# A two-layer block on eight cores: attention's transpose copies move to VectorE, and the first mixer's elementwise work is spread over GpSimd and second buffers

**Profiler page.** How to read it: one execution, slowest core, us unless ns; L and a number is a source line. 1 busy time by engine, 2 the same in 40 slices (tenths; PEclk the granted TensorE clock), 3 DMA queues, 4 the chain that set the end, 5 groups by cost and what they waited for, 6 DMA issues and landing times.

```text
span 13737.3 us, 93316 instructions; the slowest of 8 cores (13688.6 to 13737.3 us)
## 1 busy us (share of the span) xinstructions
PE 7147.1 (52%) x27218; PEld 2725.2 (20%) x27218; DVE 4714.2 (34%) x6638; ACT 2995.4 (22%) x4432; POOL 363.8 (3%) x675
## 2 busy tenths in 40 slices
PE   2232232322344445445555555455556878878787
PEld 1110111111111111112122122121122323323233
DVE  4545545455433334433333333433342010010100
ACT  1111211112110101043434433434421000010100
POOL 0000000000000000000000000000001000010100
PEclk6565565555666777655555555555568999989899
DMA  1000000000113122222222222121115656656565
GB/s 21 0 25 0 7 19 0 19 7 0 48 46 92 28 77 59 74 71 67 70 66 69 70 66 66 71 67 67 68 64 102 127 103 122 126 102 128 102 123 112
DMA packets 276161, 876.64 MB, mean 64 GB/s; under 512 B 51430, under 2 KB 52506, under 8 KB 238426
## 3 DMA queue, kind: packets, MB, share of 16 engines
q0 software_dynamic: 112576, 399.47, 16.7%
q1 hardware_dynamic: 163098, 471.20, 10.3%
HBM read 1068.23 MB, written 201.33 MB: 92 GB/s over the span
## 4 chain that ended last, share of the span: by engine, by line
PE 35%; DVE 27%; DMA 15%; issue 11%; ACT 11%; DVEq 1%; ACTq 0%; SPq 0%; POOLq 0%; POOL 0%
PE pspool L375 4%; DVE a_mrow L809 4%; DVE a_yc L805 4%; PE pspool L393 4%; PE pspool L1238 4%; DMA f_wbuf<-h2Tt 3%; DMA f_wbuf<-h1Tt 3%; PE pspool L849 3%; ACT a_ptb L842 3%; DMA q_sbc<-sT 3%; PE pspool L219 3%; PE pspool L559 2%; ACT a_relw L781 2%; PE pspool L224 2%; PE pspool L800 2%
## 5 line engine op out<-in xcount | busy, mean ns | idle before, releaser
L1238 PE MATMUL pspool<-g_sqt,g_o 128*4 128x128 f32 x2048 | 477.2, 412 | 1558.1 <-ACT g_sqt L1232 1558.1
L805 DVE TENSOR_TENSOR a_yc<-pspool,a_rpe 128x512 f32<-128x512 f32 x1024 | 708.4, 692 | 1674.4 <-PE pspool L800 1355.9
L834 PE MATMUL pspool<-a_ident,a_praw 128*128 128x128 bf16 x4096 | 563.2, 304 | 1325.9 <-ACT a_ptb L842 1302.5
L375 PE MATMUL pspool<-f_t,f_wbuf 128*128 128x512 bf16 x4096 | 955.5, 395 | 145.0 <-DMA f_wbuf<-h1Tt 121.6
L393 PE MATMUL pspool<-f_t,f_wbuf 128*128 128x512 bf16 x4096 | 910.6, 381 | 143.4 <-DMA f_wbuf<-h2Tt 119.8
L816 ACT ACTIVATE a_praw<-a_yc,a_mrow 128x2048 bf16<-128x2048 f32 x256 | 512.3, 2001 | 1559.5 <-DVE a_mrow L812 1559.5
L416 DVE TENSOR_SCALAR f_y<-pspool,f_s3c 128x512 f32<-128x512 f32 x32 | 24.0, 751 | 2396.0 <-PE pspool L411 2396.0
L781 ACT CAST a_relw<-pspool 128x512 bf16<-128x512 f32 (+1 forms) x1280 | 666.6, 521 | 469.1 <-PE pspool L775 392.9
L775 PE MATMUL pspool<-a_tab,a_qp 64*128 64x512 bf16 (+1 forms) x1280 | 577.5, 490 | 326.5 <-ACT a_relw L781 308.8
L800 PE MATMUL pspool<-a_kp,a_qp 64*128 64x512 bf16 x1024 | 527.1, 564 | 308.6 <-DVE a_yc L805 259.6
L834 PEld LDWEIGHTS pspool<-a_ident,a_praw 128*128 128x128 bf16 x4096 | 370.4, 132 | 1554.8 <-issue 1554.8
(11 more groups left out here) (254 smaller groups left out, 8261.7 us busy)
## 6 DMA issues: line engine op xcount, KB each, us to landing
reld<-a_relw SPq DMA_DIRECT2D x256, 544.0 KB, 2.7
a_rpe<-reld SPq DMA_DIRECT2D x256, 512.0 KB, 3.4
f_wbuf<-h1Tt POOLq DMA_DIRECT2D x128, 1024.0 KB, 8.4
f_wbuf<-h2Tt POOLq DMA_DIRECT2D x128, 1024.0 KB, 8.4
f_wbuf<-w1Tt POOLq DMA_DIRECT2D x128, 256.0 KB, 5.0
f_wbuf<-w2Tt POOLq DMA_DIRECT2D x128, 256.0 KB, 5.0
f_wbuf<-w3Tt POOLq DMA_DIRECT2D x32, 1024.0 KB, 8.2
hdram<-q_yc SPq DMA_DIRECT2D x12, 2048.0 KB, 7.6
```

The source lines that it names most:

```text
L375: P.op("tensor", lambda e, g=g, wb=wb, bk_=bk_: e.matmul(out=ps_mm[bk_], lhsT=wb[:, g, :], rhs=t1[:, g, :], start=(g == 0), stop=(g == NH ...
L805: P.op("vector", lambda e, js=js, pi=pi, b=b, sf=sf: e.tensor_tensor(out=sf[:, js * 512:(js + 1) * 512], in0=P.psb(b), in1=rpe[:, pi, js * ...
L834: P.op("tensor", lambda e, kc=kc, pi=pi, tb=tb: e.matmul(out=P.pspool[:, tb, (kc % 4) * 128:(kc % 4) * 128 + 128], lhsT=praw[:, pi, kc * 1 ...
L1238: P.op("tensor", lambda e, sub=sub, first=first, last=last: e.matmul(out=P.pspool[0:4, 7, sub * 128:(sub + 1) * 128], lhsT=o32[:], rhs=sqt ...
```

**Timings so far.**

| | before |
|---|---|
| time, median of 2 runs | 13761.25 us (13756.06 to 13766.44) |
| profiled execution: its own time | 13738.36 us |
| profiled execution: span of the slowest core | 13737.3 us |
| PE (TensorE matmuls) busy | 7147.1 us, 52% |
| DVE (VectorE) busy | 4714.2 us, 34% |
| ACT (ScalarE) busy | 2995.4 us, 22% |
| POOL (GpSimd) busy | 363.8 us, 3% |
| granted TensorE clock, share of full speed, mean of the core | 0.675 |

**Computes.**

```python
# first sublayer, K=32 heads of H=32 channels, M=4 angles
z = causal_conv4(x @ in_proj_w) + conv_b
x_val, x_gate, s_raw = z[..., :D], silu(z[..., D:2*D]), z[..., -K:]
p = exp(clip(score_scale * s_raw, -20, 20))
phi = x_val[..., None] * theta
poly = w[0] + w[1] * x5 - w[2] * x5**2            # x5 = x_val[..., None]
re_m, im_m = poly * cos(phi), poly * sin(phi)
num_re, num_im, den = cumsum over time of (p_w * re_m, p_w * im_m, p_w)   # p_w = p * time_weight
re, im = num_re / max(den, 1e-4), num_im / max(den, 1e-4)
rs = rsqrt((sum(re**2) + sum(im**2)) / (2*H*M) + 1e-5)
y = (re * rs * norm @ W_re + im * rs * norm @ W_im) * x_gate @ out_proj_w

# third sublayer, 16 heads of 64 channels, S = 2048
scores = q @ k.T * scale
rel = q @ table.T                                 # then shifted row by row
attn = softmax(scores + shifted(rel))
y = (attn @ v) @ wo.T + bo
```

**Change tried.** In the attention, the copy of four transposed tiles from PSUM to `ptb4` is recorded for VectorE and no longer for ScalarE. In the mixer, `scr` and `sqt` get two slices each, and the angles alternate between two sets of slices of `tmp`, each with its own name. The squares go to `tmp` slices 3 and 7. The wrap of the phase is recorded for GpSimd, with the fused multiply and add written as two operations, and so are the first three operations of the polynomial. Their number falls on VectorE and rises on GpSimd; the order of recording is as before.

```diff
-                        P.op("scalar", lambda e, g4=g4, icq=icq, tb=tb: e.copy(
+                        P.op("vector", lambda e, g4=g4, icq=icq, tb=tb: e.tensor_copy(
                             out=ptb4[:, 4 * g4:4 * g4 + 4, icq * 128:icq * 128 + 128],
...
-    scr = P.sbuf("g_scr", [128, TCC], F32)
-    sqt = P.sbuf("g_sqt", [128, TCC], F32)
+    scr = P.sbuf("g_scr", [128, 2, TCC], F32)
+    sqt = P.sbuf("g_sqt", [128, 2, TCC], F32)
...
-                dst, dstk = scr, "g_scr"
-                dsl = (slice(0, nrow), slice(0, TCC))
+                dst, dstk = scr, f"g_scr{ct % 2}"
+                dsl = (slice(0, nrow), ct % 2, slice(0, TCC))
...
         for g in range(NT):
+            gp = g % 2
+            sck = f"g_scr{gp}"
...
-            P.op("vector", lambda e, g=g: e.tensor_scalar(
-                out=scr[:], in0=z2c[:, g, :], scalar1=wcols[:, 3:4],
+            P.op("gpsimd", lambda e, g=g, gp=gp: e.tensor_scalar(
+                out=scr[:, gp, :], in0=z2c[:, g, :], scalar1=wcols[:, 3:4],
...
+            P.op("gpsimd", lambda e, g=g, gp=gp: e.tensor_mul(
+                out=scr[:, gp, :], in0=scr[:, gp, :], in1=z2c[:, g, :]),
...
+            P.op("gpsimd", lambda e, gp=gp: e.tensor_scalar(
+                out=scr[:, gp, :], in0=scr[:, gp, :], scalar1=wcols[:, 0:1],
...
             for m in range(4):
+                mp = m % 2
+                tk = f"g_tmpA{mp}"
+                sqk = f"g_sqt{mp}"
+                t0, t1, t2 = 4 * mp + 0, 4 * mp + 1, 4 * mp + 2
+                sq = sqt[:, mp, :]
+                P.op("vector", lambda e, g=g, m=m, sq=sq: e.tensor_scalar(
+                    out=sq, in0=z2c[:, g, :], scalar1=thc[:, m, g:g + 1],
...
+                P.op("gpsimd", lambda e, sq=sq, t2=t2: e.tensor_scalar(
+                    out=tmp[:, t2, :], in0=sq, scalar1=PI, scalar2=None,
+                    op0=ALU.is_gt), reads=[sqk], writes=[tk])
+                P.op("gpsimd", lambda e, sq=sq, t1=t1: e.tensor_scalar(
+                    out=tmp[:, t1, :], in0=sq, scalar1=-PI, scalar2=None,
+                    op0=ALU.is_lt), reads=[sqk], writes=[tk])
+                P.op("gpsimd", lambda e, t1=t1, t2=t2: e.tensor_sub(
+                    out=tmp[:, t2, :], in0=tmp[:, t2, :], in1=tmp[:, t1, :]),
+                    reads=[tk], writes=[tk])
-                P.op("vector", lambda e: e.scalar_tensor_tensor(
-                    out=tmp[:, 1, :], in0=tmp[:, 2, :], scalar=-2 * PI,
-                    in1=sqt[:], op0=ALU.mult, op1=ALU.add),
+                P.op("gpsimd", lambda e, t1=t1, t2=t2: e.tensor_scalar(
+                    out=tmp[:, t1, :], in0=tmp[:, t2, :], scalar1=-2 * PI,
+                    scalar2=None, op0=ALU.mult),
+                    reads=[tk], writes=[tk])
+                P.op("gpsimd", lambda e, sq=sq, t1=t1: e.tensor_add(
+                    out=tmp[:, t1, :], in0=tmp[:, t1, :], in1=sq),
+                    reads=[tk, sqk], writes=[tk])
+                P.op("gpsimd", lambda e, t1=t1: e.tensor_scalar(
+                    out=tmp[:, t1, :], in0=tmp[:, t1, :], scalar1=PI,
                     scalar2=-PI, op0=ALU.min, op1=ALU.max),
...
+                    sqs = (3, 7)[ri]
+                    P.op("scalar", lambda e, m=m, ri=ri, sqs=sqs: e.activation(
+                        out=tmp[:, sqs, :], in_=numf[:, 2 * m + ri, :], func=AF.Square),
+                        reads=["g_numf"], writes=[f"g_sqb{ri}"])
```

More of the change, by code:

```diff
@@ L1132, in build_l0attn @@
                 P.op("scalar", lambda e, ct=ct: e.activation(
-                    out=gate[:, ct - 8, :], in_=scr[:], func=AF.Silu),
-                    reads=["g_scr"], writes=["g_gate"])
+                    out=gate[:, ct - 8, :], in_=scr[:, ct % 2, :], func=AF.Silu),
+                    reads=[f"g_scr{ct % 2}"], writes=["g_gate"])
         P.op("vector", lambda e: e.tensor_copy(
@@ L1166, in build_l0attn @@
                 start=True, stop=True), reads=["g_selg", "g_pw"], writes=["psb6"])
-            P.op("vector", lambda e, g=g: e.tensor_scalar(
-                out=scr[:], in0=z2c[:, g, :], scalar1=wcols[:, 3:4],
+            P.op("gpsimd", lambda e, g=g, gp=gp: e.tensor_scalar(
+                out=scr[:, gp, :], in0=z2c[:, g, :], scalar1=wcols[:, 3:4],
                 scalar2=wcols[:, 1:2], op0=ALU.mult, op1=ALU.add),
[L1170 to L1179, removed]
-            for m in range(4):
-                P.op("vector", lambda e, g=g, m=m: e.tensor_scalar(
-                    out=sqt[:], in0=z2c[:, g, :], scalar1=thc[:, m, g:g + 1],
-                    scalar2=None, op0=ALU.mult),
[L1184 to L1193, removed]
-                P.op("vector", lambda e: e.scalar_tensor_tensor(
-                    out=tmp[:, 1, :], in0=tmp[:, 2, :], scalar=-2 * PI,
-                    in1=sqt[:], op0=ALU.mult, op1=ALU.add),
-                    reads=["g_tmp", "g_sqt"], writes=["g_tmp"])
-                P.op("vector", lambda e: e.tensor_scalar(
-                    out=tmp[:, 1, :], in0=tmp[:, 1, :], scalar1=PI,
-                    scalar2=-PI, op0=ALU.min, op1=ALU.max),
[L1201 to L1212, removed]
-                    scalar2=1.0, op0=ALU.mult, op1=ALU.add),
[L1214 to L1220, removed]
@@ new lines, in build_l0attn @@
+                reads=["g_z2c", "g_wcols"], writes=[sck])
+            P.op("gpsimd", lambda e, g=g, gp=gp: e.tensor_mul(
+                out=scr[:, gp, :], in0=scr[:, gp, :], in1=z2c[:, g, :]),
+                reads=[sck, "g_z2c"], writes=[sck])
+            P.op("gpsimd", lambda e, gp=gp: e.tensor_scalar(
+                out=scr[:, gp, :], in0=scr[:, gp, :], scalar1=wcols[:, 0:1],
+                scalar2=None, op0=ALU.add), reads=[sck, "g_wcols"], writes=[sck])
+            P.op("vector", lambda e, gp=gp: e.tensor_mul(
+                out=scr[:, gp, :], in0=scr[:, gp, :], in1=P.psb(6)),
+                reads=[sck, "psb6"], writes=[sck])
@@ new lines, in build_l0attn @@
+            for m in range(4):
+                mp = m % 2
[5 more added lines that the diff above has]
+                    out=sq, in0=z2c[:, g, :], scalar1=thc[:, m, g:g + 1],
+                    scalar2=None, op0=ALU.mult),
+                    reads=["g_z2c", "g_thc"], writes=[sqk])
+                P.op("gpsimd", lambda e, sq=sq, t2=t2: e.tensor_scalar(
[16 more added lines that the diff above has]
+                    out=tmp[:, t1, :], in0=tmp[:, t1, :], scalar1=PI,
+                    scalar2=-PI, op0=ALU.min, op1=ALU.max),
+                    reads=[tk], writes=[tk])
+                P.op("scalar", lambda e, t0=t0, t1=t1: e.activation(
+                    out=tmp[:, t0, :], in_=tmp[:, t1, :], func=AF.Sin),
+                    reads=[tk], writes=[tk])
+                P.op("scalar", lambda e, t1=t1, t2=t2: e.activation(
+                    out=tmp[:, t2, :], in_=tmp[:, t1, :], func=AF.Sin, scale=0.5),
+                    reads=[tk], writes=[tk])
+                P.op("scalar", lambda e, t2=t2: e.activation(
+                    out=tmp[:, t2, :], in_=tmp[:, t2, :], func=AF.Square),
+                    reads=[tk], writes=[tk])
+                P.op("vector", lambda e, t1=t1, t2=t2: e.tensor_scalar(
+                    out=tmp[:, t1, :], in0=tmp[:, t2, :], scalar1=-2.0,
+                    scalar2=1.0, op0=ALU.mult, op1=ALU.add),
+                    reads=[tk], writes=[tk])
+                P.op("vector", lambda e, t1=t1, gp=gp: e.tensor_mul(
+                    out=tmp[:, t1, :], in0=tmp[:, t1, :], in1=scr[:, gp, :]),
+                    reads=[tk, sck], writes=[tk])
+                P.op("vector", lambda e, t0=t0, gp=gp: e.tensor_mul(
+                    out=tmp[:, t0, :], in0=tmp[:, t0, :], in1=scr[:, gp, :]),
+                    reads=[tk, sck], writes=[tk])
@@ L1221, in build_l0attn @@
                 for ri in range(2):
-                    src = 1 - ri
+                    src = (t1, t0)[ri]
                     cc = g * 8 + m * 2 + ri
@@ L1227, in build_l0attn @@
                         op0=ALU.add, op1=ALU.add),
-                        reads=["g_tmp", "g_zeros", "g_carry"], writes=["g_numf"])
+                        reads=[tk, "g_zeros", "g_carry"], writes=["g_numf"])
                     P.op("vector", lambda e, m=m, ri=ri, cc=cc: e.tensor_copy(
@@ L1231, in build_l0attn @@
                         reads=["g_numf"], writes=["g_carry"])
-                    P.op("scalar", lambda e, m=m, ri=ri: e.activation(
-                        out=sqt[:], in_=numf[:, 2 * m + ri, :], func=AF.Square),
-                        reads=["g_numf"], writes=["g_sqt"])
+                    sqs = (3, 7)[ri]
+                    P.op("scalar", lambda e, m=m, ri=ri, sqs=sqs: e.activation(
+                        out=tmp[:, sqs, :], in_=numf[:, 2 * m + ri, :], func=AF.Square),
+                        reads=["g_numf"], writes=[f"g_sqb{ri}"])
                     for sub in range(4):
@@ L1237, in build_l0attn @@
                         last = (m == 3 and ri == 1 and sub == 3)
```

(6 more changed lines are left out.)

**Forecast.** Serial chains in two stages were taken to bound the kernel: attention +360 us, mixer about unchanged (+400 us GpSimd against gains of 324, 30 and 48 us). Predicted 14,110 us, between 13,930 and 14,290; slower by over 2% 0.68.

**Outcome.** Run time went up by 4.8%.

The changed kernel takes 14469.24 us (median of 11 runs) against 13811.28 us (median of 10) in the same session: ratio 1.0478, 95% interval 1.0444 to 1.0512. It is slower by 658 us, where 349 us were forecast (14,110 against the 13,761 us known then).

What follows compares the result with a forecast made beforehand.

Steps and rivals of the forecast that it cites:

- Attention: Second layer's attention: transpose copies on VectorE start later and cost more, about 1.5 us in each of 240 blocks, +360 us.
- Mixer, the gains: First layer's mixer: time saved by removed waits (324 and 30 us), free squares and moved polynomial (48 us).
- the wait of VectorE on TensorE: First layer's mixer: VectorE's wait for TensorE before the next multiply goes, 324 us in all.
- the silu waits: First layer's mixer: their removal gives 30 us.
- free squares and the moved polynomial: First layer's mixer: estimated at 0.75 us each per group, 48 us gained.
- Mixer, the price of GpSimd: First layer's mixer: six GpSimd operations between multiply and sine replace 3.3 us on VectorE, adding 50 to 440 us.
- the slow end: Mixer's GpSimd operations near half VectorE's rates, about +400 us, so the stage stays where it was.
- The upper bound: Mixer's six GpSimd operations at half VectorE's rates: 6.7 us per pass, adding 440 us over 128 passes.
- The strongest counter-case: Mixer: GpSimd near VectorE's rates gains some 350 us, cancelling attention's loss; time near 13,760 us; within 2% given 0.30.

**Why the direction was right and the size wrong.**

**The main cause.** Two stages grew, each by its own serial chain: the attention by 380 us and the mixer by 283 us, together 663 us, beside the 658 us that the medians differ by. In the attention, four PSUM copies per block wait on VectorE behind a scaling that needs the block's exp; with these copies alone put back on ScalarE the stage gave back 376 us. In the mixer, the six operations that wrap the phase of every angle (to [-pi, pi]) run on GpSimd and take 8.5 us from the end of VectorE's multiply, where five on VectorE took 3.2 us. Only the last square of the angle before and its sums run beside them (until 2.0 us after they begin), so nearly all of this lies on the chain; with these six alone put back on VectorE the stage gave back 620 us.

**Attention: the mechanism right, the split of its sum partly luck.** The step was: the first copy starts later by the reciprocal and the 0.75 us scaling (1.32 us), each copy costs 0.69 instead of 0.62 us, so some 1.5 us in 240 blocks, 360 us. Measured: 1.47 us per median block (13.65 to 15.12 us), and 380 us for the stage. On one core 347 of them lie between the exps within a head and 33 between heads. The later start was 1.13 us, less than booked, and from the first copy to TensorE's next work it took 2.25 us instead of 1.90, more than booked; the two misses nearly cancel. With the copies back on ScalarE the stage took 4750 us instead of 5126; with the copies on VectorE but in front of the scaling it took 4383 us. The changed kernel and this last one make the same copies on the same engine at the same price, 0.69 us each, so the 743 us between them are the place in VectorE's order.

**Mixer, the gains: right.** Booked were 324 us for the wait of VectorE on TensorE, 30 us for the silu waits and 48 us for free squares and the moved polynomial, 402 us. With the wrap on VectorE and everything else as changed, the mixer took 3306 us, 337 us less than before, though each angle has one more operation there (0.53 us, start to start; 68 us over 128 angles). That gives 405 us. The pieces can be found too, on one core of each kernel: VectorE's wait before the multiply fell from 323.7 us to nothing, its wait for the silu from 31.6 us to nothing, and the steps from one group to the next became 26 us shorter in all, 41 us without the sixth operation, where 48 us were booked.

**Mixer, the price of GpSimd: the step that failed.** It was: "At VectorE's rates they would take 3.7 us, at half those rates 6.7 us; over 128 passes this adds 50 to 440 us. I expect the slow end, about +400 us." The six took 8.5 us: 7.6 us of work, 2.5 times the 3.1 us that the same six take on VectorE, and the rest between them and before the first. Moving them from VectorE to GpSimd alone lengthened the mixer from 3306 to 3926 us, 620 us; with the 68 us for the sixth operation the term is 688 us, where 400 us were booked and 440 us were the bound. The excess is 288 us; the mixer was forecast near zero and grew by 283 us. Together with 20 us more in the attention, this one term accounts for the 309 us between 349 and 658. (The terms themselves, 360 + 400 - 402, add up to 358 us, 9 us more than was forecast.) The mechanism (six operations on one chain) was right, and its size was wrong.

The upper bound was no bound: it took half of VectorE's rate for every form of instruction. VectorE's tensor_scalar on 128x512 f32 takes 0.43 us; on GpSimd a comparison or a multiply alone took 1.49 us, 3.5 times as long. Only the two-tensor form (1.26 against 0.69 us, 1.8 times) and the min with max (0.61 against 0.43 us) stayed within a factor of 2.

The Trainium skill, GPSIMD Engine Reference, section "Elementwise — side-by-side cycle accounting", gives 1.96 times VectorE's time for a two-input f32 add of 2048 elements; the trace agrees in kind with 1.8 times at 512. The Trainium skill, GPSIMD Engine Reference, section "Engine selection", has one-input operations at roughly line rate; here a comparison alone and a multiply alone took 3.5 times VectorE's time and only the min with max came near it (1.4 times), and the measurement decides.

**The strongest counter-case** was GpSimd near VectorE's rates, with the time unchanged at 13,760 us. With the wrap truly on VectorE, and the rest as changed, the kernel took 13809.64 us, ratio 1.0013 to before: the arithmetic of that case was sound, only its condition was false.

**What stays open.** The last stage is the same in all these kernels, and its median was 3372 to 3449 us in the profiled executions of the changed kernels against 3354 us before. In the changed kernel one core had a granted clock of 0.94 to 0.96 there and ended at 14404.9 us; another fell to 0.80 and 0.82 in two stretches of 800 us and ended at 14502.6 us. Over all six profiled kernels, the cores whose mean granted clock in this stage was 0.94 or more took 3342 to 3416 us for it, and those at 0.88 or less 3449 to 3501 us; in the kernel before all eight were at 0.93 to 0.95. So about half of the 70 us in the table goes with a lower clock on some cores; the four cores of the changed kernel at 0.94 or more still took 3370 to 3416 us. The windows of the kernel after from 12000 to 12800 us, core 0 and then core 4 (busy time and count of PE, PEld, DVE, ACT and POOL; granted clock; share of the DMA engines; GB/s):

```profile
12000.00:12800.00 800.00, 640.07 (x2728) 266.18 (x2727) 63.53 (x82) 71.51 (x93) 62.38 (x118) 0.94 0.63 115
```

```profile
12000.00:12800.00 800.00, 696.00 (x2536) 273.41 (x2584) 54.78 (x70) 64.14 (x83) 52.85 (x101) 0.80 0.60 110
```

The kernel before has such executions too: one took 13920.84 us with a mean clock over the whole program of 0.645 to 0.648 on four cores, where 0.68 is usual. Whether the change has a part in how often this happens was not tried.

**What to carry to other kernels.**

Before you move an operation to an idle engine, ask what stands in front of it in that engine's order, and whether anything runs beside it: here the four copies cost 1.47 us per block behind the scaling, and in front of it the block became 1.8 us shorter than it had been with the copies on ScalarE. A second buffer pays what an engine's order lets it: the second buffers and the moved polynomial paid 405 us here by removing waits, but only the last square and sums of an angle ran beside the next one, as VectorE issues the next multiply after this angle's scans. Where no row times an engine's arithmetic, the range has to allow for more than a factor of 2 (here 1.4 to 3.5 by form, 2.5 over the chain), or that engine's chain is measured first.

**What the hardware showed unexpectedly.**

- GpSimd's tensor_scalar on 128x512 f32 took 0.61 us with min and max, 0.62 us with multiply and add by constants, 1.49 us with one operation (greater, less, or multiply), and 1.93 us with a comparison and a multiply. The polynomial's, with per-partition scalars, took 0.77 us (multiply and add, median) and 1.56 to 1.81 us (add alone, mostly 1.78 us; each of these ran beside some VectorE instruction, so what it takes by itself is not shown). A neutral second operation made one instruction 0.88 us shorter and two others 0.44 us longer.
- GpSimd instructions on the same chain followed each other after 0.14 to 0.16 us, VectorE's after about 0.1 us.
- A multiply of two SBUF tensors on VectorE took 0.99 us instead of 0.69 us when it met GpSimd's polynomial:

```profile
1589.57 1.78 POOL L1176 TENSOR_SCALAR g_scr<-g_scr,g_wcols 128x512 f32<-128x512 f32 x1 [0.18 <-POOL g_scr L1173]
1590.02 0.99 DVE L1225 TENSOR_TENSOR g_tmp<-g_tmp,g_scr 128x512 f32<-128x512 f32 x1
```

The mean of this group of multiplies rose from 692 to 756 ns, 8 us over 128 calls, so it explains next to nothing of the result. With the wrap back on VectorE the meeting fell on a scan in 22 of 256 cases: the scan took 2.19 us instead of 1.28, and GpSimd's add after it 2.27 us, so that both engines' instructions were longer. The Trainium skill, Advanced Engine Details and Errata, section "GPSIMD Details", says that the Pool engine shares a read and a write interface with VectorE and conflicts with VectorE's instructions that run in a 2-port performance mode or have two SBUF inputs; the trace agrees in this angle, the last of a group, where the polynomial of the next group runs.
